# Scoring attention heads in two 64-row halves of TensorE

## The edit

The stack of a parity of heads gets 64 rows of its own: row 8 c + t of a half holds channel c of term t, filled by transfers with a stride of 8 partitions, and the rows that no term fills are zero in the q stack. Each matmul of `p1` and `p2` now addresses one half of TensorE's rows with `tile_position=(64 * par, 0)`: 62 rows in `p1`, 64 in `p2`, where the last two rows of a half hold the two parts of the negated maxima against ones in the k stack. `p1` makes 16 matmuls of 128 columns for a batch in place of 8 of 256; `p2` makes 16 as before, in alternating halves. `maxima` makes two reductions of two banks instead of four of one. ScalarE copies the turned maxima once into a small tile (`nmT`) and then issues two transfers that put them into their rows (`send_nm`). The probabilities get a second buffer (`pt[:, b % 2]`). k and q are stacked by 12 transfers for a group in place of 18. The orders within a tick are rearranged; the stacks are cleared in layer 0 only.

```diff
-STACK_ROWS = 16 * len(Q_TERMS)
-STACKS = 3 * len(Q_TERMS)
+TILE = P // 2
+SCORE_ROWS = TILE - 2
+STACKS = 2 * len(Q_TERMS)
...
-            self.temp = self.sb("temp", [P, 4, GT])
+            self.temp = self.sb("temp", [P, 8, GT])
...
-            def p2_bank(b, half):
-                return A_BANK if b >= LATE and half == 1 else P2_BANK
+            def p1_bank(b, unit):
+                return A_BANK if b >= LATE and unit == 1 else P1_BANK
...
-                            if w == 0:
-                                sp.dma_start(q_stack[16 * t:16 * t + 16, slot], src).then_inc(stacked[slot], 16)
-                            else:
-                                for par in range(2):
-                                    r0 = 16 * t + 8 * par
-                                    sp.dma_start(k_stack[r0:r0 + 8, par, slot], src[64 * par:64 * par + 64],
-                                                 ).then_inc(stacked[slot], 16)
+                            sp.dma_start((q_stack, k_stack)[w][t:P:BLK, slot], parts[w][:, g % 2, part],
+                                         ).then_inc(stacked[slot], 16)
...
                     def copy_nm(b):
+                        r = b % 2
                         act.wait_ge(s["nm_tr"], b + 1)
+                        wait(act, nm_sent[r], 32 * (b // 2))
+                        nc.scalar.activation(nmT[:, r], nm_psum[0:MAX_ROWS], ACT.Copy).then_inc(s["nm_out"], 1)
+
+                    def send_nm(b):
+                        r = b % 2
+                        act.wait_ge(s["nm_out"], b + 1)
                         wait(act, s["p2"], 2 * (b - SLOTS * GB) + 2)
-                        rows = q_stack[STACK_ROWS:P, b // GB % SLOTS].rearrange(
-                            "p (b j t) -> p b j t", b=BLK, j=GB)[:, :, b % GB]
-                        nc.scalar.activation(rows, nm_psum[STACK_ROWS:P].unsqueeze(1).to_broadcast(
-                            [MAX_ROWS, BLK, P]), ACT.Copy).then_inc(s["nm_out"], 1)
+                        for n in range(2):
+                            rows = q_stack[SCORE_ROWS + n:P:TILE, b // GB % SLOTS].rearrange(
+                                "p (b j t) -> p b j t", b=BLK, j=GB)[:, :, b % GB]
+                            act.dma_start(rows, nmT[2 * BLK * n:2 * BLK * (n + 1), r]).then_inc(nm_sent[r], 16)
...
                     def maxima(b, unit):
-                        dve.wait_ge(s["p1"], 4 * b + unit + 1)
+                        bank = p1_bank(b, unit)
+                        dve.wait_ge(s["p1"], 2 * b + unit + 1)
                         if unit == 0:
                             wait(dve, s["split"], b - 1)
-                        nc.vector.tensor_reduce(negmax[:, b % 2, :, 2 * unit:2 * unit + 2].rearrange("p n b -> p b n"),
-                                                ps[:, P1_BANK + unit % 2].rearrange("p (b n t) -> p b n t", b=2, n=2),
+                        nc.vector.tensor_reduce(negmax[:, b % 2, :, 4 * unit:4 * unit + 4],
+                                                ps[:, bank:bank + 2].rearrange("p n (b t) -> p n b t", b=4),
                                                 AX, ALU.max, negate=True).then_inc(s["negmax"], 1)
...
                     def p1(b, unit):
...
+                        bank = p1_bank(b, unit)
+                        for j in range(4):
+                            for par in range(2):
+                                blk = 4 * unit + j
+                                last = nc.tensor.matmul(ps[:, bank + par, bass.ts(j, P)],
+                                                        cols(q_stack, b, blk, par, SCORE_ROWS),
+                                                        cols(k_stack, b, blk, par, SCORE_ROWS),
+                                                        start=True, stop=True, tile_position=(TILE * par, 0))
+                        last.then_inc(s["p1"], 1)
+
+                    def p2(b, half):
+                        pe.wait_ge(nm_sent[b % 2], 32 * (b // 2 + 1))
+                        wait(pe, s["exps"], 2 * b + half)
+                        for j in range(4):
+                            for par in range(2):
                                 blk = 4 * half + j
-                                last = nc.tensor.matmul(ps[:, p2_bank(b, half) + par, bass.ts(j, P)],
-                                                        k_cols(b, blk, P, par), q_cols(b, blk, P), start=True, stop=True)
+                                last = nc.tensor.matmul(ps[:, P2_BANK + par, bass.ts(j, P)],
+                                                        cols(k_stack, b, blk, par, TILE),
+                                                        cols(q_stack, b, blk, par, TILE),
+                                                        start=True, stop=True, tile_position=(TILE * par, 0))
                         last.then_inc(s["p2"], 1)
...
+                        if 0 <= t - 3 < B:
+                            p2(t - 3, 1)
+                        if 0 <= t < B:
...
+                            p1(t, 0)
+                        if 0 <= t - 1 < B:
...
+                            transpose_nm(t - 1)
...
+                        if 0 <= t - 4 < B:
+                            transpose_u(t - 4)
+                        if 0 <= t < B:
+                            p1(t, 1)
                         if 0 <= t - 2 < B:
...
                             p2(t - 2, 0)
...
+                        if 0 <= t - 3 < B:
+                            pv(t - 3, 0)
                             pv(t - 3, 1)
                         if 0 <= t - 4 < B:
-                            output(t - 4)
...
+                            transpose_y(t - 4)
```

More of the change, by code:

```diff
@@ L132, in build @@
             self.ident16 = self.sb("ident16", [P, P], BF16)
-            self.head_rows = self.sb("head_rows", [P, 2, BLK, P], BF16)
+            self.q_stack = self.sb("q_stack", [P, SLOTS, BLK * GT], BF16)
+            self.k_stack = self.sb("k_stack", [P, SLOTS, BLK * GT], BF16)
+            self.one_rows = self.sb("one_rows", [P, 2], BF16)
+            self.nmT = self.sb("nmT", [MAX_ROWS, 2, P], BF16)
             self.slots = self.sb("slots", [P, B, 2], U32)
@@ L160, in consts @@
         ii = self.sb("iota_int", [P, 8], mybir.dt.int32)
+        pair = self.sb("one_pair", [P, 2])
         with nc.Block() as block:
@@ L171, in _ @@
                 nc.gpsimd.tensor_copy(self.iota8[:], ii[:]).then_inc(done, 1)
+                nc.gpsimd.tensor_tensor(pair[:], self.ident[:, SCORE_ROWS:TILE], self.ident[:, TILE + SCORE_ROWS:P],
+                                        ALU.add).then_inc(done, 1)
+                pool.wait_ge(done, 6)
+                nc.gpsimd.tensor_tensor(self.one_rows[:], pair[:, 0:1].to_broadcast([P, 2]),
+                                        pair[:, 1:2].to_broadcast([P, 2]), ALU.add).then_inc(done, 1)
                 nc.gpsimd.memset(self.half[:], -0.5).then_inc(done, 1)
@@ L228, in attention @@
         gathered = [self.sem(f"a{l}_gathered{r}") for r in range(YG)]
-        cleared = [self.sem(f"a{l}_cleared{r}") for r in range(SLOTS)]
+        nm_sent = [self.sem(f"a{l}_nm_sent{r}") for r in range(2)]
+        cleared = [self.sem(f"a{l}_cleared{r}") for r in range(SLOTS)] if l == 0 else None
         C_AT, V_AT, K_AT, Q_AT, X_AT = (-4, -1, -2, 0, -2) if rope else (-4, -1, -2, 4, 2)
         STAT_AT, NORM_AT = (-9, -4) if rope else (-6, -1)
-        HIGH_AT = (2, 2) if rope else (1, 1)
-        MID_AT = (3, 3) if rope else (2, 2)
-        LATE = 20 if rope else 24
+        HIGH_AT = 3 if rope else 1
+        MID_AT = 4 if rope else 2
+        LATE = 22 if rope else 26
         GATHER = 20
@@ L277, in attention @@
             y_heads = y[:].rearrange("p (n m d) -> p m n d", n=2, m=BLK)
+            zero_word = self.zero[:].to_broadcast([P, BLK * GT // 2])
+            one_word = self.one_rows[:].bitcast(F32).to_broadcast([P, BLK * GT // 2])
             qk = "qk"
@@ L320, in stack @@
                         if part == 0 and w == 1:
-                            sp.wait_ge(cleared[slot], 1)
+                            if l == 0:
+                                sp.wait_ge(cleared[slot], 2)
                             wait(sp, s["p2"], 2 * GB * (g - SLOTS + 1))
@@ L337, in _ @@
                             load_c(g + 2)
[L338 to L342, removed]
                         for w in (1, 0):
@@ L410, in split @@
                                                 ALU.subtract).then_inc(s["split"], 1)
+                    if l == 0:
+                        nc.gpsimd.memset(q_stack[:, 2].bitcast(F32), 0.0).then_inc(cleared[2], 1)
                     for t in range(FIRST, B + 2):
@@ L469, in middle, with exp @@
                         nc.scalar.activation(parts[w][:, g % 2, 1], rest[w][:], ACT.Copy).then_inc(s["mid_" + n], 1)
[L471 to L478, removed]
+                    def exp(b, half):
+                        act.wait_ge(s["p2"], 2 * b + half + 1)
+                        wait(act, s["pv"], 2 * (b - 2) + half + 1)
```

(96 more changed lines are left out.)

75 lines of the change are left out of this document (18 added, 57 removed).

## The computation

```python
# x, ctx: 32 batches x 128 tokens x 128 channels; 16 heads of width 8
q = rope(layernorm(x) @ Wq.T); k = rope(ctx @ Wk.T); v = ctx @ Wv.T   # rope in layer 0 only
scores = einsum('bhqd,bhkd->bhqk', q, k) / sqrt(8)
x = x + softmax(scores, axis=-1) @ v @ Wo.T
x = x + ffn0(layernorm(x))     # 8 experts of width 512, the best 2 of each token, and a shared one
# layer 1: the same attention without rope, then a second ffn (8 experts of width 32, the best one)
```

## Baseline

| | |
|---|---|
| median of three runs | 725.97 us |
| profiled execution, span | 724.2 us |
| TensorE busy | 655.8 us (91%) |
| VectorE busy | 497.5 us (69%) |
| ScalarE busy | 439.3 us (61%) |
| GpSimd busy | 293.2 us (40%) |

### Profiler output for the unedited kernel

How to read it: one execution, slowest core, us unless ns; L and a number is a source line. 1 busy time by engine, 2 the same in 40 slices (tenths; PEclk the granted TensorE clock), 3 DMA queues, 4 the chain that set the end, 5 groups by cost and what they waited for, 6 DMA issues and landing times. The chain is left out here.

```text
span 724.2 us, 19629 instructions
## 1 busy us (share of the span) xinstructions
PE 655.8 (91%) x6708; PEld 496.3 (69%) x6708; DVE 497.5 (69%) x1423; ACT 439.3 (61%) x756; POOL 293.2 (40%) x476
## 2 busy tenths in 40 slices
PE   5879999999978999999999997927899999997997
PEld 4646766766656777899999997714666766664553
DVE  6778888778862606566667776628799977765862
ACT  5348888888844343455555554516788888883443
POOL 5764545441131377771027600456674322212100
PEclk9989999999998999999999998968999999997999
DMA  7698775556107111332225412686454545300011
GB/s 216 98 130 132 156 131 113 108 102 101 38 16 239 58 56 63 119 116 81 75 77 137 108 57 83 131 121 126 99 100 103 92 79 81 54 2 1 30 43 44
DMA packets 73408, 67.26 MB, mean 93 GB/s; under 512 B 9041, under 2 KB 64226, under 8 KB 73058
## 3 DMA queue, kind: packets, MB, share of 16 engines
q1 hardware_dynamic: 58802, 52.37, 35.3%
q0 software_dynamic: 4096, 8.40, 4.6%
q10 hardware_dynamic: 10416, 5.25, 2.7%
HBM read 22.07 MB, written 16.65 MB: 53 GB/s over the span
## 5 line engine op out<-in xcount | busy, mean ns | idle before, releaser
L609 DVE TENSOR_REDUCE a_negmax<-psum 128x4 f32<-128x512 f32 x256 | 164.2, 684 | 6.9 <-PE psum L729 6.3
L476 ACT ACTIVATE temp<-psum 128x1024 f32<-128x1024 f32 x128 | 131.0, 1024 | 19.0 <-PE psum L747 12.8
L729 PE MATMUL psum<-a_k_stack,a_q_stack 96*128 96x256 bf16 x512 | 83.1, 280 | 8.0 <-DVE a_negmax L609 5.1
L761 PE MATMUL psum<-temp,a_v_st 128*18 128x128 f32 x2048 | 81.3, 276 | 4.3 <-ACT a_q_stack L491 1.1
L1389 PE MATMUL psum<-f_bxT,f_bw 128*128 128x128 f32 x624 | 82.6, 275 | 1.5 <-DVE f_bw L1240 1.5
L1403 PE MATMUL psum<-f_w,f_h 128*128 x624 | 82.3, 275 | 0.0
L407 POOL CAST a_nm_cols<-a_negmax 128x16 bf16<-128x16 f32 x64 | 13.6, 213 | 166.7 <-DVE a_negmax L609 166.5
L964 POOL DMA_INDIRECT xs<-scratch,slots x64 | 62.5, 976 | 44.5 <-DVE slots L1179 25.6
L747 PE MATMUL psum<-a_q_stack,a_k_stack 128*128 128x128 bf16 x1024 | 79.8, 222 | 0.5
L761 PEld LDWEIGHTS psum<-temp,a_v_st 128*18 128x18 f32 x2048 | 46.4, 97 | 45.8 <-issue 39.3
L1389 PEld LDWEIGHTS psum<-f_bxT,f_bw 128*128 128x128 f32 x624 | 75.8, 192 | 1.8 <-ACT f_bxT L1051 1.7
(11 more groups left out here) (195 smaller groups left out, 1204.4 us busy)
## 6 DMA issues: line engine op xcount, KB each, us to landing
a_k_stack<-a_k_parts SPq DMA_DIRECT2D x192, 64.0 KB
a_q_stack<-a_q_parts SPq DMA_DIRECT2D x96, 128.0 KB
xs<-zeros ACTq DMA_DIRECT2D x8, 640.0 KB, 5.1
f_w<-in_f_w SPq DMA_DIRECT2D x18, 256.0 KB, 5.1
scratch<-xs SPq DMA_DIRECT2D x18, 256.0 KB, 3.1
ys<-f_y_out SPq DMA_DIRECT2D x18, 256.0 KB
scratch<-in_ctx SPq DMA_DIRECT2D x16, 256.0 KB, 7.4
x<-in_x SPq DMA_DIRECT2D x8, 256.0 KB, 5.7
```

Source lines behind the costliest of these rows:

```text
L476: nc.scalar.activation(pt[:, unit].rearrange("p a b t -> p (a b t)"), ps[:, bank:bank + 2].rearrange("p a n -> p (a n)"), ACT.Exp, scale=S ...
L609: nc.vector.tensor_reduce(negmax[:, b % 2, :, 2 * unit:2 * unit + 2].rearrange("p n b -> p b n"), ps[:, P1_BANK + unit % 2].rearrange("p ( ...
L729: last = nc.tensor.matmul(ps[:, P1_BANK + unit % 2, 2 * j * P:2 * (j + 1) * P], q_cols(b, blk, STACK_ROWS), k_cols(b, blk, STACK_ROWS, sli ...
L761: last = nc.tensor.matmul(ps[32 * j:32 * j + V_COLS, PV_BANK, bass.ts(half, P)], v_st[:, b % 2, c0:c0 + V_COLS], pt[:, half, par, j], star ...
```

## A guess before measuring

TensorE was taken to set the pace, busy 95 to 99%; after the change TensorE and VectorE near 4.3 us, with waits 4.6 a batch, 0.6 saved over 64 batches, 38 us: 688 us, range 666 to 712.

## On the chip

New time over old: 1.0097, so slower.

The kernel with the change takes 733.81 us (median of 18 runs, 728.86 to 739.86) against 726.22 us before (18 runs): a ratio of 1.0097, 95% interval 1.0072 to 1.0122. It is 1% slower; 688 us was forecast. The ratio is that of the fast runs: one of the 18 after the change, 739.86 us, was in a slower state and is left out of it.

The account below looks back on a forecast made before the run.

Parts of the forecast that it names:

- TensorE's saving in the score passes: Score passes on TensorE, 1.2 and 1.24 us a batch: 0.8 us saved a batch, bringing TensorE to 4.4 us.
- The 0.8: Middle between overlapping row halves, each pass about 0.65 us, and 32 serial weight loads of 60 ns, 1.9 us.
- the column tiles of the value products: Value products on TensorE: four column tiles take 40 ns a piece in busy time where one lasts 275, showing overlap.
- ScalarE's term: ScalarE's copy of the maxima, 1.02 us a batch, becomes a short copy and two issues; ScalarE falls to some 3.8 us.
- some waits, 4.6 us: TensorE and VectorE level near 4.3 us a batch; with waits between them 4.6 expected, 0.6 saved over 64 batches.
- The 5.2 us a batch: Batch time before the change, from the 80 us of the groups, which hold some 15.2 batches.
- The way named for a slower time: Transfer of the maxima, behind stack traffic, lands later than the tick allows: some 740 us; chance of slower 0.09.

## Afterwards

### Why the prediction was wrong

It forecast 688 us, 38 us won, from 0.6 us a batch over 64 batches; the kernel became 7.6 us slower (733.81 against 726.22).

**The main cause: a ring of ScalarE and TensorE that goes round in 4.74 us, longer than any engine's own work on a batch.** In it stand the issue of the two transfers by ScalarE (1.05 us a batch) between two exponentials, and the output product on TensorE, which waits for one of ScalarE's copies and has the second half of the second score pass behind it (0.9 us of waiting by ScalarE). Where no groups are left to make (the q and k of four batches at a time), the kernel before took 4.34 us a batch in the steady part, so the change costs 0.4 there. With the transfers issued by the sync engine in place of ScalarE that period fell to 4.10 us and the kernel to 719.01; with the output product alone moved behind the second score pass, to 4.0 and 711.16; with both changed, to 3.84 and 3.60 in the two layers and 708.60, 2.6% faster than before the change. Of the 46 us between the forecast and the measured time these two edits give back 25.

**TensorE's saving in the score passes was sized rightly.** The prediction said 0.8 us a batch; the two passes fell from 2.44 to 1.58 us. The 0.8 was a middle taken between overlapping halves and weight loads of 60 ns a piece that stay serial; the trace sides with the overlap, for the loads of 64 rows fell to 31 ns a piece (8.1 us for 264). With the ring gone, a batch without groups takes 3.60 to 3.84 us where it took 4.34: the time was there to be had. That row halves overlap was read from the column tiles of the value products, and it held.

**ScalarE's term failed.** The prediction let the copy of the maxima, 1.02 us, become "a short copy and two issues" and brought ScalarE to 3.8 us of some 4.4. The copy is 0.25 us, but each issue holds ScalarE's queue for 0.51, so that 1.3 us stand where 1.02 stood; the prediction had left some 0.4 for all three. The trace after prices an issue in one line (shortest, median and longest in ns, first and last start in us):

```profile
L486 ACTq DMA_DIRECT2D q_stack<-nmT x128: 502/514/1109, 39.3 to 649.0; - x128
```

The page hides it: issues are not counted as busy, so ScalarE's busy time fell from 439.3 to 372.3 us while its turn grew longer. The Trainium skill, in "DMA: Bandwidth & Descriptors", section "Issuing engines are not separate DMA queues", says that spreading issues over engines only saves the time that it takes to initiate a transfer, "which is usually small relative to the DMA itself". Here it was not small: the pair took 1.83 us from its first issue to its last packet, and 1.05 of that was ScalarE's. In "Perfetto Trace Analysis", section "What 'DMA-bound' means", the Trainium skill says that the slices on an issuing engine's sequencer track are descriptor generation and not data movement; the trace agrees, with 1.05 us under ACTq and the first packet 1.16 us after the issue began.

**The orders were not followed.** The sum took the longest engine's work and added some waits, 4.6 us. The change also reordered every engine's tick, and a ring through two in-order engines is no engine's busy time: in the stretch at 4.74 us TensorE was busy for 72% (19.66 of 27.3 us between 165.7 and 193.0), where before the change it was busy for 98%. In layer 0 its granted clock then fell to 0.50 from 193.0 to 213.4 us, and two batches there took 5.38 and 5.78 us; so the 8.0 us lost in that part of layer 0 are the ring and a slower clock together. Nothing in the prediction followed one exponential to the next.

**One stretch stood for all.** The 5.2 us a batch and the 0.6 saved were read between 80 and 160 us and multiplied by 64. Before the change a batch took 5.32 us while groups were made and 4.34 in the steady part behind, so nearly half of the batches had another starting point.

**While groups are made, only 0.3 us a batch came back in layer 0** (5.32 to 5.02) of the 0.6 forecast. Neither the issues nor the output product hold it: with both moved it is 4.92, with TensorE busy for 39.05 of 40 us between 100 and 140. There the profile has TensorE busy nearly without a break, though its score passes are 0.86 us shorter: by busy time it works 4.80 us a batch, 0.47 less than before the change (39.61 of 40 us at 5.32 a batch). So the saving of the passes did not become a saving of the engine in full, and the prediction's 4.4 us a batch for TensorE was missed. Some of the rest shows as waiting: TensorE's idle time before it turns the maxima over (a transpose), for GpSimd's split of them, is 29.0 us over the whole trace, weight loads and matmuls counted together, where it was 1.2 before. How the remainder divides, and what the other 0.4 us of TensorE's time are, was not settled.

**A second cause in the first half of layer 1**, 5.33 to 5.80 us a batch, some 5 us in all. GpSimd splits the maxima behind its gathers of expert rows, and the change has TensorE wait for that split early in the tick; one such wait was 2.85 us, in a batch that took 9.54. With the gathers left out the stretch took 5.32 us a batch and that batch 4.97. Nearly the whole difference to that run lies in four batches, and in three of them TensorE's granted clock was 0.50 for 3.4 to 6.8 us; the wait and the clock behind it were not separated, and no run leaves the gathers out of the kernel before the change. Moving the turning of the maxima later is no remedy: that alone made the kernel 774.61 us, with the turning behind products that wait for VectorE and ScalarE's copy behind the turning.

**The way named for a slower time was another one.** The prediction let the transfer land too late, with 740 us; that sum is a wait of 1.0 us less the 0.8 saved, 0.2 us over 64 batches, although the forecast itself counted 0.6 saved. The transfer landed at least 2.3 us before it was needed in every batch, and issued into the sync engine's queue, among the stacks, it made the kernel faster. That the time of that rival was nearly met is luck; its mechanism was not there.

### What to carry to other kernels

Price a transfer that replaces a copy by what its issue takes of the issuing engine, which no busy share shows; give it to an engine that does not stand in the loop. When a change frees the busiest engine, follow one item through the new order, from one use of a buffer to the next, before dividing the work by engines: the ring through two in-order engines is the time to beat. Read the period of each stretch by itself, since a kernel that makes its inputs beside its work has two periods. And before a slow batch is put down to a wait, look at the granted clock there.

### What the runs showed of the hardware

Row halves of TensorE work at the same time: 16 matmuls of 62 rows and 128 columns took 0.79 us of busy time a batch (13.0 us for 264), where 8 of 96 rows and 256 columns took 1.2, though that pass needs twice as many weight loads as before. Two matmuls of different halves start about 4 ns apart. Weight loads of 64 rows in alternating halves took 8.1 us for 264, those of 128 rows 14.7 us for 246. A transfer of 4 KB between partitions holds ScalarE's queue for 0.51 us, more than the activation of 32 partitions by 128 that made its data (0.25 us). One reduction of 1,024 elements takes 1.21 us; two of 512, 0.69 us each, overlap and took 1.29 us back to back before the change, so joining two saves 0.08 us.
